# Queries of all rows in one pass of 512 columns, and weights requested behind the tiles of x

## Chip, cores and metric

The kernel runs on the 8 cores of one Trainium2 chip. Each core takes 512 rows of the input and needs nothing from the others. The time is that of the slowest core, in microseconds (us) on the device.

## Reference

A gated cross-attention block is followed by a gated feed-forward block whose three matrix products first round both operands to blocks of 16 in a 4-bit grid. What is computed per row of `x` (2 x 2048 rows of 512):

```
x = x + tanh(g_xattn) * attention(layernorm(x), ctx)       # 16 heads of 32, 128 keys, masked
    with q = layernorm(x) @ w_q.T, k = ctx @ w_k.T, v = ctx @ w_v.T, then softmax, @ v, @ w_o.T
x = x + tanh(g_ffn) * ffn(layernorm(x))
    ffn(y) = fp4(silu(fp4(y) @ fp4(w_gate).T) * (fp4(y) @ fp4(w_up).T)) @ fp4(w_down).T
```

`w_gate` and `w_up` are 1408 x 512, `w_down` is 512 x 1408. `fp4` scales each block of 16 by its largest absolute value over 6 and rounds it to the grid 0, 0.5, 1, 1.5, 2, 3, 4, 6.

## Kernel before

Every core holds 4 tiles (NT = 4) of 128 rows. Each engine's program is a list of stages written out by hand in `SP_ORDER`, `PE_ORDER`, `ACT_ORDER`, `DVE_ORDER` and `POOL_ORDER`; `turn_x*3` means the next three tiles of stage `turn_x`. Within an engine the stages run strictly in that order, and semaphores tie the engines together.

The start works as follows. SP requests the four tiles of x (L419), each 256 KB, the query weights `wq` (L431, 1 MB), the other projection weights, and the 20 chunks of feed-forward weights (L411, 512 KB each for the first). All go through one queue, in the order of `SP_ORDER`. DVE takes the statistics of each tile of x as it lands (L828, L832), POOL turns the variance into a reciprocal root (L477, L479), DVE normalises the tile (L836), PE transposes it in four matmuls against the identity (`turn_x`, L386), and ACT copies the result from PSUM to `xt` (L710).

`query(j)` multiplies one 128-column part of `wq` with one tile of rows: 16 calls of 4 matmuls, 128 x 128 in f32, where tile t needs only its own `xt_copy`. The profile has two records for each f32 matmul (128 for these 64). Tile t fills PSUM bank t, and `q_copy(t)` (L714) moves it to `q`, scaled. Then come the keys (`key`, L553), the scores (L576 adds the mask, L581), the softmax's exponentials (L759), the transposes of the probabilities, the product with `v`, and `project_out` (L635, 128x512 in f32).

The feed-forward weights run through a pipeline of their own: load, largest value per block (`w_peaks`, L277 on DVE), sizes, inverse, division (L318 on POOL), rounding by a magic number through PSUM (L328 on ACT, L335 and L342 on DVE), rescaling (L498) and a split in two f16 halves (L750, L502), then a transposing DMA (`turn`, L416). Three raw chunks fit at once, so `load_w(k)` waits for the division of chunk k - 3.

`gate_up` (L664) works through 12 slots, three groups of hidden units by four tiles, two calls each. `h` of a slot goes through the same rounding (`gated` L918, peaks, inverse, division L318, rounding, rescaling L350), is transposed (`turn_h`) and multiplied with the down weights (`down`, L692). Downs 0 to 7 all use one PSUM bank, X_BANK, so `down(i)` waits until `add_down(i - 1)` (L950 on DVE) has emptied it:

```
elif i < LAST:
    pe.wait_ge(added, i)
```

Of the kernel before, what the change touches and what calls it, by code (L numbers as in the profile page):

```python
# [19 lines left out]
P = 128  # L20
D = 512
DC = D // P
# [49 lines left out]
x*3 load wq x load gates load*2 mask wk ctx wv load*2 wo turn load*2 turn load turn*2 load turn load turn load*2 turn*2 load  # L72
turn*2 load*2 turn load turn*3 load*3 turn*6
"""
PE_ORDER = """
turn_x*3 query*5 turn_x query*9 key*2 query*2 key*2 scores value turn_p*4 scores sum_p weigh_v spread_inverses turn_p*2
project_out turn_p project_out turn_p scores sum_p weigh_v turn_p spread_inverses turn_p*3 project_out*2 scores sum_p weigh_v
spread_inverses turn_p project_out turn_p*2 project_out turn_p turn_fx weigh_v sum_p gate_up spread_inverses turn_fx gate_up
project_out*2 gate_up turn_fx gate_up*3 turn_fx turn_h gate_up*6 turn_h down gate_up*2 turn_h down gate_up*2 turn_h down
# [5 lines left out]
w_scale*3 w_magic exps*4 p_copy*4 v_copy w_hi w_magic exps*2 o_copy w_hi exps p_copy*2 exps p_copy w_magic p_copy w_scale ffn_x  # L85
w_hi exps*2 o_copy exps*2 w_magic ffn_square x_sizes p_copy*4 w_hi x_magic ffn_x w_hi exps o_copy w_magic exps*2 p_copy x_sizes
exps w_scale p_copy*3 x_magic fx_hi ffn_x o_copy ffn_square x_sizes w_magic ffn_square w_hi silu w_sizes w_scale x_magic fx_hi
w_sizes w_scale w_magic w_hi h_sizes ffn_x fx_hi x_sizes w_scale h_magic silu ffn_square x_magic w_hi w_magic fx_hi w_sizes silu
h_sizes h_hi w_sizes w_scale h_magic w_magic silu w_hi h_sizes*2 silu w_sizes h_magic w_sizes silu w_magic h_sizes h_hi w_scale
h_magic w_hi w_scale w_hi w_scale w_magic w_sizes silu h_magic h_hi h_sizes w_hi w_magic*2 h_sizes silu w_hi w_scale h_hi silu  # L90
w_sizes h_magic w_scale h_sizes w_hi h_magic w_sizes*2 h_hi w_scale w_magic silu w_magic h_hi h_sizes w_hi h_magic h_sizes h_hi
w_hi w_magic silu h_magic*2 w_scale h_sizes silu w_magic w_hi w_scale h_hi w_hi h_sizes h_hi h_magic*2 h_hi*3
# [3 lines left out]
w_peaks x_normal w_peaks w_invert w_raise w_invert w_round w_peaks w_raise w_round w_invert mask_bias w_peaks w_raise gate_scale  # L96
w_peaks w_round w_invert maxima*4 w_raise w_invert w_round w_peaks*2 maxima*2 inverses w_invert maxima attention_out w_raise
maxima w_round w_peaks attention_residual w_raise w_invert maxima*3 inverses maxima w_round attention_out x_peaks w_raise
x_invert w_round w_invert attention_residual w_peaks x_raise maxima inverses x_round maxima attention_out maxima*2 x_peaks
w_raise x_invert w_round w_invert attention_residual w_peaks fx_lo x_raise x_peaks x_round inverses x_invert w_raise  # L100
attention_out w_round w_peaks x_raise x_round fx_lo gated w_invert h_peaks attention_residual w_raise h_invert x_peaks w_round
fx_lo x_invert h_raise h_round gated x_raise x_round w_invert w_peaks*2 h_peaks fx_lo w_raise h_invert w_round w_invert h_raise
gated h_round w_invert h_peaks w_raise gated h_peaks h_invert w_peaks h_invert w_round gated w_peaks h_raise h_round h_lo
w_invert w_raise h_peaks w_round add_down h_raise h_lo gated w_peaks h_round h_peaks h_invert w_raise w_round w_invert*2 h_raise
h_lo h_round add_down gated w_raise w_round h_peaks h_invert w_raise h_invert w_round w_peaks gated h_peaks w_peaks h_lo h_raise
add_down w_peaks h_invert h_round gated h_peaks h_raise h_round h_lo w_invert*2 w_raise add_down w_round w_invert gated w_raise
w_round h_lo h_peaks h_raise h_round h_invert h_lo w_raise h_invert w_round add_down gated h_raise h_round h_peaks h_raise
h_round add_down w_raise w_round h_lo h_invert gated h_peaks add_down h_invert h_lo h_raise h_round h_raise add_down h_lo
h_round h_lo add_down*2 h_lo add_down*2
"""  # L110
POOL_ORDER = """
x_root*3 w_sizes w_divide x_root w_sizes*2 w_divide*2 w_sizes w_rescale*2 w_lo w_divide w_sizes*2 w_lo w_divide w_rescale
w_divide w_sizes w_rescale w_lo w_sizes w_lo w_rescale w_divide*2 w_lo w_sizes w_rescale ffn_rstd x_divide w_rescale w_lo
w_divide w_lo x_rescale w_sizes x_divide w_rescale w_divide ffn_rstd x_rescale ffn_rstd x_divide w_lo w_rescale x_rescale w_lo
h_divide w_divide x_divide w_rescale x_rescale h_rescale w_lo w_divide h_divide w_rescale ffn_rstd w_divide w_lo h_divide*2
w_rescale h_rescale*2 w_divide*2 w_rescale w_lo*2 h_divide w_rescale w_divide w_lo h_rescale*2 w_rescale w_divide h_divide w_lo
w_rescale h_divide w_lo h_rescale h_divide w_divide h_rescale w_rescale w_divide w_rescale w_lo h_rescale h_divide*2 w_divide
w_lo h_rescale w_rescale w_lo w_rescale w_lo h_divide*2 h_rescale*3
# [13 lines left out]
def flamingo_rows(nc, x, ctx_t, mask, gates, proj, w_all, out):  # L132
# [19 lines left out]
    with ExitStack() as top:  # L152
# [250 lines left out]
        with nc.Block() as block:  # L403
            @block.sync
            def _(sp):
                def load_w(k):
                    units, width = CHUNKS[k][3:5]
                    if k >= RAW:
                        sp.wait_ge(wqu["divided"], k - RAW + 1)
                    n = units * width  # L410
                    sp.dma_start(w_raw[:, k % RAW, 0:n], w_all[:, chunk_col[k]:chunk_col[k] + n]).then_inc(w_loaded[k % RAW], 16)  # L411
# [18 lines left out]
                def load_wq(_):  # L430
                    sp.dma_start(wq, proj[:, 0]).then_inc(wq_loaded, 16)  # L431
# [90 lines left out]
            def _(pe):  # L522
# [9 lines left out]
                def query(j):  # L532

                    t, m = divmod(j, DC)
                    if j == 0:
                        pe.wait_ge(wq_loaded, 16)
                    if m == 0:
                        pe.wait_ge(x_copied, t + 1)
                    part, rows = slice(m * P, (m + 1) * P), slice(t * P, (t + 1) * P)
                    for c in range(DC):  # L540
                        last = nc.tensor.matmul(ps[:, t, part], wq[:, c, part], xt[:, c, rows], start=(c == 0), stop=(c == DC - 1))  # L541
                    if m == DC - 1:
                        last.then_inc(q_done, 1)
# [479 lines left out]
```

## Time and profile before

| | us |
|---|---|
| median of 3 runs (207.33 to 207.78) | 207.72 |
| the profiled execution | 206.46 |
| its span on the slowest core, core 1 | 204.7 |
| spans of cores 0, 2, 3 | 204.0, 204.5, 203.9 |
| spans of cores 4 to 7 | 179.9 to 181.8 |
| PE busy on core 1 | 187.2 |
| DVE, POOL, ACT busy on core 1 | 151.2, 144.4, 117.8 |

The span runs from the first to the last instruction of a core. What lies between it and the 206.46 us is outside the instructions. Cores 0 to 3 are one die, cores 4 to 7 the other. Busy matmuls are pipelined and overlap slightly, so the busy time of PE is a little more than the array's own work.

### The profile page before, as it was taken

The numbers are of one execution on the slowest core, as the hardware profiler recorded it, in microseconds if no ns is written. First come the engines' busy times: TensorE is split into PE (matmuls) and PEld (weight loads), VectorE is DVE, ScalarE is ACT, GpSimd is POOL, SyncE is SP. The second block draws the span as 40 slices with busy tenths as digits, with TensorE's granted clock in tenths as the row PEclk, the third lists the DMA queues.
The fourth block names the chain that finished last, engine by engine and source line by source line (L and its number), as shares of the span: only waits on it lengthen the run. The fifth ranks groups of instructions, "written<-read, shape, count | busy, mean of one in ns | idle before, by whom it ended". The sixth has DMA issues, their size and how long they took to land.

```text
span 204.7 us, 3518 instructions; the slowest of 8 cores (179.9 to 204.7 us)
## 1 busy us (share of the span) xinstructions
PE 187.2 (91%) x1192; PEld 111.8 (55%) x1192; DVE 151.2 (74%) x227; ACT 117.8 (58%) x273; POOL 144.4 (71%) x134
## 2 busy tenths in 40 slices
PE   0089999899999999999999899999999999999893
PEld 0079999468667485664444344444444555555451
DVE  2479938496869789788796794959697567777852
ACT  2015561599979989799573763474552664553310
POOL 4186993958689896779698599497969367766410
PEclk9999888888888888888888888888888888899999
DMA  6996999673763664094142827016252350622122
GB/s 81 245 365 189 285 298 353 148 195 111 122 136 100 157 42 115 4 206 76 27 97 57 156 69 188 2 38 111 58 118 70 71 102 0 42 40 40 38 101 104
DMA packets 39489, 24.34 MB, mean 119 GB/s; under 512 B 35120, under 2 KB 35632, under 8 KB 38960
## 3 DMA queue, kind: packets, MB, share of 16 engines
q1 hardware_dynamic: 39472, 24.12, 50.7%
q8 instruction: 9, 0.15, 0.3%
q14 instruction: 8, 0.07, 0.1%
HBM read 14.42 MB, written 1.05 MB: 76 GB/s over the span
## 4 chain that ended last, share of the span: by engine, by line
PE 87%; DMA 4%; ACT 3%; DVE 3%; issue 1%; SPq 1%; ACTq 0%
PE ps L664 34%; PE ps L692 15%; PE ps L635 8%; PE ps L541 8%; PE ps L386 7%; DMA w_raw<-w_all_dram 4%; PE ps L581 3%; PE ps L576 2%; PE ps L563 2%; PE ps L553 2%; ACT probabilities L759 2%; PE ps L615 2%; PE ps L601 2%; PE ps L623 1%; DVE neg_max L867 1%
## 5 line engine op out<-in xcount | busy, mean ns | idle before, releaser
L664 PE MATMUL ps<-wgu,fx_hi 128*128 128x512 f16 (+1 forms) x192 | 62.6, 413 | 0.9 <-DVE fx_lo L903 0.9
L502 POOL TENSOR_TENSOR w_halves<-w_level,w_halves 128x1024 f16<-128x1024 f32 (+2 forms) x20 | 36.0, 1800 | 8.1 <-ACT w_halves L750 7.9
L664 PE MATMUL ps<-wgu,fx_lo 128*128 128x512 f16 (+1 forms) x96 | 39.6, 413 | 0.0
L318 POOL TENSOR_TENSOR w_value<-w_raw,w_inverse 128x1024 f32<-128x1024 f32 (+2 forms) x20 | 32.5, 1626 | 5.9 <-DVE w_inverse L311 5.1
L498 POOL TENSOR_TENSOR w_level<-w_level,w_scale 128x1024 f32<-128x1024 f32 (+2 forms) x20 | 32.5, 1627 | 5.4 <-DVE w_level L342 5.1
L664 PEld LDWEIGHTS ps<-wgu,fx_hi 128*128 128x128 f16 x192 | 20.6, 108 | 25.8 <-issue 19.7
L692 PE MATMUL ps<-wd,projections 128*128 128x512 f16 x132 | 33.3, 406 | 0.6 <-DVE x L950 0.6
L386 PE MATMUL ps<-ident,probabilities 128*128 128x128 f32 x124 | 21.5, 314 | 11.2 <-DVE probabilities L836 10.9
L328 ACT ACTIVATE ps<-w_value 128x1024 f32<-128x1024 f32 (+2 forms) x20 | 17.6, 880 | 18.0 <-DVE w_level L342 9.2
L386 PEld LDWEIGHTS ps<-ident,probabilities 128*128 128x128 f32 x124 | 17.5, 161 | 17.8 <-issue 14.1
L277 DVE TENSOR_REDUCE w_peak<-w_raw 128x64 f32<-128x1024 f32 (+2 forms) x20 | 20.2, 1018 | 4.3 <-DMA w_raw<-w_all_dram 4.2
L692 PEld LDWEIGHTS ps<-wd,projections 128*128 128x128 f16 x132 | 13.5, 103 | 16.1 <-issue 8.8
L335 DVE SCALAR_TENSOR_TENSOR w_level<-ps,w_value 128x1024 f32<-128x1024 f32 (+2 forms) x20 | 20.5, 1024 | 1.9 <-ACT ps L328 1.8
L750 ACT ACTIVATE w_halves<-w_level 128x1024 f16<-128x1024 f32 (+2 forms) x20 | 18.0, 902 | 4.7 <-POOL w_level L498 4.7
L342 DVE SCALAR_TENSOR_TENSOR w_level<-ps,w_level 128x1024 f32<-128x1024 f32 (+2 forms) x20 | 20.1, 1007 | 0.2
L759 ACT ACTIVATE probabilities<-ps,neg_max 128x128 f32<-128x128 f32 x64 | 17.8, 403 | 2.5 <-DVE neg_max L867 2.3
L635 PE MATMUL ps<-projections 128*128 128x512 f32 x32 | 18.1, 705 | 0.3 <-DVE projections L885 0.3
L541 PE MATMUL ps<-probabilities,projections 128*128 128x128 f32 x128 | 17.4, 304 | 0.0
L664 PEld LDWEIGHTS ps<-wgu,fx_lo 128*128 128x128 f16 x96 | 10.4, 108 | 12.6 <-issue 9.8
L541 PEld LDWEIGHTS ps<-probabilities,projections 128*128 128x128 f32 x128 | 17.1, 220 | 0.1
L318 POOL TENSOR_TENSOR probabilities<-probabilities,h_inverse 128x512 f32<-128x512 f32 (+1 forms) x12 | 11.8, 984 | 6.4 <-DVE h_inverse L311 6.4
L350 POOL TENSOR_TENSOR probabilities<-probabilities,h_upper 128x512 f32<-128x512 f32 (+1 forms) x12 | 11.7, 984 | 6.2 <-DVE probabilities L342 6.2
(88 smaller groups left out, 272.3 us busy)
## 6 DMA issues: line engine op xcount, KB each, us to landing
w_raw<-w_all_dram SPq DMA_DIRECT2D x14, 512.0 KB, 4.9
projections<-proj_dram SPq DMA_DIRECT2D x2, 1024.0 KB, 11.5
early<-proj_dram SPq DMA_DIRECT2D x2, 1024.0 KB, 11.0
x<-x_dram SPq DMA_DIRECT2D x4, 256.0 KB, 7.1
out_dram<-xn SPq DMA_DIRECT2D x4, 256.0 KB, 2.3
w_raw<-w_all_dram SPq DMA_DIRECT2D x4, 192.0 KB, 2.9
w_raw<-w_all_dram SPq DMA_DIRECT2D x2, 256.0 KB, 3.5
context<-mask_dram SPq DMA_DIRECT2D x1, 256.0 KB, 6.2
```

Of the source, the lines that this page charges most:

```text
L277: nc.vector.tensor_reduce(qu["peak"][:, k % 2, 0:nb], blocked(src, n), AX, ALU.max, apply_absolute_value=True).then_inc(qu["peaked"], 1)
L318: nc.gpsimd.tensor_tensor(blocked(qu["value"][:, k % 2], n), blocked(src, n), per_block(qu["inverse"][:, k % DEPTH], n), ALU.mult).then_in ...
L335: nc.vector.scalar_tensor_tensor(out=qu["level"][:, k % 2, 0:n], in0=magic[:, 0:n], scalar=MAGIC_BASE, in1=qu["value"][:, k % 2, 0:n], op0 ...
L342: nc.vector.scalar_tensor_tensor(out=level, in0=magic[:, 0:n], scalar=MAGIC_BASE, in1=level, op0=ALU.max, op1=ALU.subtract).then_inc(qu["r ...
L386: last = nc.tensor.transpose(ps[:, bank, c * P:(c + 1) * P], src[:, c * P:(c + 1) * P], ident[:])
L498: nc.gpsimd.tensor_tensor(level, level, per_block(w_scale[:, k % DEPTH], n), ALU.mult).then_inc(wqu["scaled"], 1)
L502: nc.gpsimd.tensor_tensor(w_half(k, 1), w_final(k), w_half(k, 0), ALU.subtract).then_inc(w_split, 1)
L541: last = nc.tensor.matmul(ps[:, t, part], wq[:, c, part], xt[:, c, rows], start=(c == 0), stop=(c == DC - 1))
L635: last = nc.tensor.matmul(ps[:, X_BANK, :], ot[t % 2][:, c, :], wo[:, c, :], start=(c == 0), stop=(c == DC - 1))
L664: last = nc.tensor.matmul(ps[:, 2 * (i % 2) + side, 0:n * P], a[:, t, c, :], wgu[:, side, u0:u0 + n, c, part], start=(c == 0 and first), s ...
L692: last = nc.tensor.matmul(down_bank(i), a[:, t, u0 + u, :], units[:, :, u, part], start=(u == 0 and a is ht_hi and part == 0), stop=(u == ...
L759: last = nc.scalar.activation(prob[:, r, c * KEYS:(c + 1) * KEYS], ps[:, r, c * KEYS:(c + 1) * KEYS], ACT.Exp, bias=neg_max[:, t % 2, hd:h ...
```

## The change

`query(m)` now multiplies one 128-column part of `wq` with all 512 rows at once: 4 calls of 4 matmuls, 128 x 512, into bank m. It therefore waits for all four `xt_copy`. `q_copy(m)` moves bank m. SP requests all four tiles of x and the gates before any weights, and holds the request for `wq` until tile 0 of x has landed and the one for chunk 0 until tile 1 has landed. All five orders are new.

```diff
 SP_ORDER
-x*3 load wq x load gates load*2 mask wk ctx wv load*2 wo turn load*2 turn load turn*2 ...
+x*2 gates x*2 wq load*2 ctx load wk mask load*3 wv turn load*2 turn wo load turn*2 ...
 PE_ORDER (start)
-turn_x*3 query*5 turn_x query*9 key*2 query*2 key*2 scores value ...
+turn_x*4 query*4 key*4 scores value ...
 PE_ORDER (from the first gate_up of group 1 on)
-... turn_fx turn_h gate_up*6 turn_h down gate_up*2 turn_h down gate_up*2 turn_h down
-gate_up*4 turn_h down turn_h gate_up*2 turn_h down gate_up down turn_h gate_up down turn_h down turn_h down turn_h down turn_h
-down*2
+... turn_fx turn_h gate_up*4 turn_h gate_up down gate_up turn_h gate_up*2 down gate_up*2 turn_h down gate_up*6 turn_h down
+turn_h gate_up down turn_h down turn_h down gate_up turn_h down turn_h down turn_h down turn_h down*2
 ACT_ORDER (start)
-xt_copy w_magic xt_copy gates_tanh w_scale xt_copy w_scale*2 w_magic xt_copy q_copy*2 w_hi w_magic q_copy w_hi q_copy k_copy
+gates_tanh xt_copy*4 w_scale*2 w_magic w_scale q_copy w_magic q_copy w_hi w_scale*2 q_copy*2 w_magic k_copy
 DVE_ORDER (start)
-constants x_statistics x_aggregate x_statistics*2 x_normal x_aggregate*2 w_peaks x_normal*2 w_invert x_statistics x_aggregate
+x_statistics x_aggregate x_statistics x_normal x_aggregate x_statistics x_aggregate x_statistics x_aggregate x_normal gate_scale
+x_normal*2 w_peaks w_invert w_peaks*2 w_invert*2 w_raise w_round w_peaks w_raise w_peaks w_round w_invert constants w_invert
 DVE_ORDER (end)
-... add_down w_raise w_round h_lo h_invert gated h_peaks add_down h_invert h_lo h_raise h_round h_raise add_down h_lo
-h_round h_lo add_down*2 h_lo add_down*2
+... h_round add_down w_raise w_round h_peaks add_down h_lo h_invert gated h_peaks h_raise h_lo h_round h_invert add_down h_lo
+h_raise h_round h_lo add_down*2 h_lo add_down*2
 POOL_ORDER (start)
-x_root*3 w_sizes w_divide x_root w_sizes*2 w_divide*2 w_sizes w_rescale*2 w_lo ...
+x_root*4 w_sizes w_divide w_sizes*2 w_divide*2 w_rescale w_sizes*2 w_lo w_rescale ...

 load_w(k)
+                    if k == 0:
+                        sp.wait_ge(x_loaded[1], 16)
                     if k >= RAW:
                         sp.wait_ge(wqu["divided"], k - RAW + 1)
 load_wq(_)
+                    sp.wait_ge(x_loaded[0], 16)
                     sp.dma_start(wq, proj[:, 0]).then_inc(wq_loaded, 16)
 query
-                def query(j):
-                    t, m = divmod(j, DC)
-                    if j == 0:
-                        pe.wait_ge(wq_loaded, 16)
-                    if m == 0:
-                        pe.wait_ge(x_copied, t + 1)
-                    part, rows = slice(m * P, (m + 1) * P), slice(t * P, (t + 1) * P)
-                    for c in range(DC):
-                        last = nc.tensor.matmul(ps[:, t, part], wq[:, c, part], xt[:, c, rows], ...)
-                    if m == DC - 1:
-                        last.then_inc(q_done, 1)
+                def query(m):
+                    if m == 0:
+                        pe.wait_ge(wq_loaded, 16)
+                        pe.wait_ge(x_copied, NT)
+                    part = slice(m * P, (m + 1) * P)
+                    for c in range(DC):
+                        last = nc.tensor.matmul(ps[:, m, 0:ROWS], wq[:, c, part], xt[:, c, :], ...)
+                    last.then_inc(q_done, 1)
 q_copy
-                def q_copy(t):
-                    act.wait_ge(q_done, t + 1)
-                    nc.scalar.activation(q[:, :, t * P:(t + 1) * P], in_chunks(t), ACT.Copy, scale=Q_SCALE).then_inc(q_copied, 1)
+                def q_copy(m):
+                    act.wait_ge(q_done, m + 1)
+                    nc.scalar.activation(q[:, m, :], ps[:, m, 0:ROWS], ACT.Copy, scale=Q_SCALE).then_inc(q_copied, 1)
```

## Rows read from the trace of the kernel before

**Rows 1.** The page, core 1: PE busy; PE clock in 40 slices.

```profile
PE 187.2 (91%) x1192; PEld 111.8 (55%) x1192; DVE 151.2 (74%) x227; ACT 117.8 (58%) x273; POOL 144.4 (71%) x134
...
PEclk9999888888888888888888888888888888899999
```

**Rows 2.** All cores by die: span and granted clock.

```profile
die 0 (median of its cores): 204.3 us, clock 0.851
die 1 (median of its cores): 181.1 us, clock 0.998
```

**Rows 3.** Waits of PE, core 1: total, times, longest, in us.

```profile
PE ps L386 <- DVE probabilities L836: 10.9, 2, 10.2
PE ps L664 <- DVE fx_lo L903: 0.9, 1, 0.9
PE ps L576 <- ACT k_t L718: 0.9, 1, 0.9
PE ps L692 <- DVE x L950: 0.6, 1, 0.6
```

**Rows 4.** Timeline, core 1, start: us, length, instruction, idle before.

```profile
8.14 1.42 DVE L828 BATCH_NORM_STATS2 stats<-x 128x6 f32<-128x512 f32 x2 [2.60 <-DMA x<-x_dram]
9.48 0.53 DVE L836 TENSOR_SCALAR probabilities<-x,moments,rstd 128x512 f32<-128x512 f32 x1
...
10.29 1.22 DVE L277 TENSOR_REDUCE w_peak<-w_raw 128x64 f32<-128x1024 f32 x1
...
11.28 0.60 ACT L710 ACTIVATE probabilities<-ps 128x512 f32<-128x512 f32 x1 [9.27 <-PE ps L386]
...
11.42 1.18 DVE L836 TENSOR_SCALAR probabilities<-x,moments,rstd 128x512 f32<-128x512 f32 x2
...
12.01 1.97 PE L386 MATMUL ps<-ident,probabilities 128*128 128x128 f32 x8 [0.77 <-DVE probabilities L836]
...
14.34 0.69 DVE L828 BATCH_NORM_STATS2 stats<-x 128x6 f32<-128x512 f32 x1 [1.06 <-DMA x<-x_dram]
```

**Rows 5.** Chain that ended last, core 1: start, length, what, count.

```profile
19.61 9.60 PE ps L541 x72
...
31.34 2.13 PE ps L541 x16
...
66.75 4.20 PE ps L635 x8
```

**Rows 6.** The same chain view, core 5, whose clock stays at 1.0.

```profile
20.28 8.04 PE ps L541 x72
...
51.90 1.72 PE ps L635 x4
```

**Rows 7.** Timeline, core 0: its second and third tile of x.

```profile
6.44 1.36 DVE L828 BATCH_NORM_STATS2 stats<-x 128x6 f32<-128x512 f32 x2 [1.10 <-DMA x<-x_dram]
```

**Rows 8.** Stretches, core 1: busy time (records) per engine, clock, DMA, GB/s.

```profile
14.00:15.00 1.00, 1.00 (x6) 1.00 (x6) 0.66 (x1) 0.00 (x0) 1.00 (x1) 1.00 1.04 398
...
19.00:20.00 1.00, 1.00 (x10) 1.00 (x9) 1.00 (x2) 0.25 (x1) 0.96 (x1) 0.81 0.94 338
```

**Rows 9.** DMA of core 1, 5 to 6 us, then 10 to 11.

```profile
DMA packets 18, 0.04 MB, mean 37 GB/s; under 512 B 0, under 2 KB 0, under 8 KB 18
...
DMA packets 42, 0.34 MB, mean 344 GB/s; under 512 B 0, under 2 KB 0, under 8 KB 0
```

**Rows 10.** Issue to landing, core 1: tiles of x (L419); wq (L431).

```profile
DMA to landing us min/median/max: 3.9/7.1/11.3
...
DMA to landing us min/median/max: 11.1/11.1/11.1
```

**Rows 11.** Timeline, core 1, the last slot of h.

```profile
186.79 0.62 DVE L918 SCALAR_TENSOR_TENSOR probabilities<-ps,f_rstd,probabilities 128x384 f32<-128x384 f32 x1 [0.19 <-issue]
...
194.60 0.84 POOL L350 TENSOR_TENSOR probabilities<-probabilities,h_upper 128x384 f32<-128x384 f32 x1 [2.17 <-DVE probabilities L342]
...
196.99 0.49 PE L386 MATMUL ps<-ident,probabilities 128*128 128x128 f32 x3
```

More of the change, by code:

```diff
@@ L71 @@
 SP_ORDER = """
-x*3 load wq x load gates load*2 mask wk ctx wv load*2 wo turn load*2 turn load turn*2 load turn load turn load*2 turn*2 load
-turn*2 load*2 turn load turn*3 load*3 turn*6
+x*2 gates x*2 wq load*2 ctx load wk mask load*3 wv turn load*2 turn wo load turn*2 load*2 turn*3 load*2 turn*2 load*2 turn
+load*2 turn*2 load turn*2 load*2 turn*6
 """
 PE_ORDER = """
-turn_x*3 query*5 turn_x query*9 key*2 query*2 key*2 scores value turn_p*4 scores sum_p weigh_v spread_inverses turn_p*2
-project_out turn_p project_out turn_p scores sum_p weigh_v turn_p spread_inverses turn_p*3 project_out*2 scores sum_p weigh_v
@@ L78 @@
-spread_inverses turn_p project_out turn_p*2 project_out turn_p turn_fx weigh_v sum_p gate_up spread_inverses turn_fx gate_up
-project_out*2 gate_up turn_fx gate_up*3 turn_fx turn_h gate_up*6 turn_h down gate_up*2 turn_h down gate_up*2 turn_h down
-gate_up*4 turn_h down turn_h gate_up*2 turn_h down gate_up down turn_h gate_up down turn_h down turn_h down turn_h down turn_h
-down*2
+turn_x*4 query*4 key*4 scores value turn_p*4 scores sum_p weigh_v spread_inverses turn_p*2 project_out turn_p*2 project_out
@@ L82 @@
+scores sum_p weigh_v turn_p spread_inverses turn_p*2 project_out*2 turn_p scores sum_p weigh_v spread_inverses turn_p
+project_out turn_p*3 project_out turn_fx weigh_v sum_p gate_up spread_inverses turn_fx gate_up project_out*2 gate_up turn_fx
+gate_up*3 turn_fx turn_h gate_up*4 turn_h gate_up down gate_up turn_h gate_up*2 down gate_up*2 turn_h down gate_up*6 turn_h down
+turn_h gate_up down turn_h down turn_h down gate_up turn_h down turn_h down turn_h down turn_h down*2
 """
 ACT_ORDER = """
-xt_copy w_magic xt_copy gates_tanh w_scale xt_copy w_scale*2 w_magic xt_copy q_copy*2 w_hi w_magic q_copy w_hi q_copy k_copy
@@ L85 @@
[L85 to L92, printed above, removed]
+gates_tanh xt_copy*4 w_scale*2 w_magic w_scale q_copy w_magic q_copy w_hi w_scale*2 q_copy*2 w_magic k_copy w_hi w_magic exps*4
@@ L100 @@
[L100 to L108, printed above, removed]
@@ new lines @@
+w_raise x_invert w_round w_peaks attention_residual x_raise w_invert maxima*2 inverses x_round maxima attention_out maxima
+w_raise x_peaks w_round x_invert w_invert w_peaks attention_residual x_raise fx_lo x_round x_peaks inverses w_raise x_invert
+w_round attention_out w_invert fx_lo x_raise x_round gated h_peaks w_raise attention_residual h_invert w_peaks x_peaks w_round
+fx_lo x_invert h_raise gated h_round h_peaks x_raise x_round h_invert w_peaks*2 w_invert fx_lo gated w_raise h_peaks w_round
@@ new lines @@
+w_invert*2 h_lo h_invert h_raise gated h_round w_peaks w_raise w_round h_peaks h_raise gated h_round h_lo h_peaks h_invert
+w_raise w_invert h_invert w_round add_down h_raise h_round w_peaks w_raise w_round gated w_peaks h_peaks gated h_peaks
+w_invert*2 h_raise h_round add_down h_lo w_raise h_invert w_peaks w_round h_invert gated w_raise w_peaks w_round w_peaks
+add_down w_invert*2 gated h_raise h_peaks h_round h_peaks w_invert h_raise h_invert h_round h_lo w_raise gated w_round h_peaks
+w_raise w_round h_lo h_raise h_invert h_round add_down h_invert w_raise w_round h_lo h_raise add_down h_round h_lo gated h_raise
```

31 lines of the change are left out of this document (19 added, 12 removed).

## Prediction

> **What bounds the kernel.** I first looked at the dies. Cores 0 to 3 are granted 0.85 of PE's clock on average and take 204.3 us; cores 4 to 7 keep about 1.0 and take 181.1 us [rows 2]. The time is therefore set by the slowed die, and by its core 1. The page's clock line shows where: full speed for the first slices, 0.8 from there, full speed again in the last five [rows 1]. On core 1 the clock falls to 0.81 at about 19 us [rows 8].
>
> Then the page. PE is busy 187.2 of 204.7 us, and its waits add up to little more than the start: 10.9 us for the first normalised tiles, and after that 0.9 for `fx_lo`, 0.9 for `k_copy`, 0.6 for `add_down` and three smaller ones, about 3.2 us in all [rows 1, 3]. So from 12.0 us to the end, core 1 is a queue of PE work with some 3 us of holes. Three things can move the time: when PE starts, how much array time the queries take, and holes that the new orders open or close.
>
> **Array time of the queries.** Removed: 128 records of 128 columns. Added: 32 records of 512 columns. On core 1, under the lowered clock, 72 records of the old form take 9.60 us, 0.133 each, and the last 16 take 2.13 us, the same [rows 5]. The 512-column f32 form is not in the old query, but `project_out` has it: 8 records in 4.20 us, 0.525 each [rows 5]. That is 128 x 0.133 = 17.07 against 32 x 0.525 = 16.80, so 0.27 us less. At full clock, core 5 has 8.04 / 72 = 0.112 and 1.72 / 4 = 0.430 [rows 6], so 14.3 against 13.8, 0.5 us less. The old query was already streaming with the weight loads hidden; the wider form gains 0.3 to 0.5 us over the whole phase and no more.
>
> **When the queries can start.** Before, the third turned tile is done at about 13.98 on core 1 (12.01 + 1.97), and tile 0's queries begin right there; tile 3's statistics start only at 14.34 and are no hindrance, since 12 calls come before its own [rows 4]. After, no query runs until tile 3 is turned and copied, so DVE's string of small operations is on the path. I walk it from the landing of tile 1, which is where DVE waits in both versions (8.14 on core 1, [rows 4]).
>
> Prices from [rows 4]: statistics 0.70 (1.42 for two), normalise 0.53 for one and 1.18 for two, 0.2 for an aggregate with its handover, 1.97 for two transposed tiles of 8 records, 0.60 for `xt_copy`. New order: statistics 1, normalise 0, aggregate 1, statistics 2, aggregate 2, statistics 3, aggregate 3, normalise 1, `gate_scale`, normalise 2, normalise 3. Sum: 3 x 0.70 + 3 x 0.2 + 4 x 0.53 + 0.15 = 4.97, so the last normalised tile is there at about 13.1. The peaks of chunk 0 (1.22 us at 10.29, [rows 4]), which before stood ahead of normalise 1, are gone from this place; they pay for tile 3's statistics. Normalise 1 therefore starts near 11.4, as before (11.42). PE turns tile 1 from about 11.9, and tiles 1 to 3 at 0.98 each end at 14.9. The copy of tile 3 adds 0.60 and a handover: the queries start at 15.6. Meanwhile tile 3 of x must have landed by 10.3 (statistics 3). Before, it landed at 3.05 + 11.3 = 14.3, right behind `wq` at 2.58 + 11.1 = 13.7 [rows 10]. After, it follows tile 2, and 256 KB at the 344 GB/s of that time [rows 9] are 0.8 us: about 9. `wq` then takes another 3.1 us and is there by 12.5, so neither transfer is on the path.
>
> **The sum for the query phase on core 1.** Before: the chain's last query record ends at 33.48; the first 16 key records (2.13 us) lie between the queries, so without them the phase would end at 31.35 [rows 5]. This includes turning tile 3. After: from 15.6 to 19.0 at full clock, 3.4 / 0.430 = 7.9 records; the other 24.1 at 0.525 take 12.65 us; with 0.2 for the last record's drain that is 31.85. So 0.5 us later, although the array has less to do. Starting 1.6 us later costs 1.6; the wide form gives back 0.3 to 0.4; the fourth turn, now ahead of the start, gives back about 0.5; the rest is the slow beginning. Of that: from 14 to 15 us core 1 starts only 6 records a us, against 10 from 19 to 20 at 0.81 [rows 8]. This is the lower of PE's two levels, 1.2 GHz, after a first stretch of idle and transposes. Before, it hit some ten query records; after, it hits transposes mostly, and I take it as over by 15.6. If it lasts to 17, as it may, 0.7 us are added.
>
> The other cores differ in how early tile 1 lands. On core 0 it is at 6.44 [rows 7], 1.7 us earlier, and the same walk puts its queries at 13.9. There the old queries, beginning at some 12.3, ran longer at 1.2 GHz and so lose less by being put off: I take 0. For core 1, which sets the time, it is 0.5.
>
> **Keys, scores, attention.** Keys now follow all queries, the same 32 records. The wait for `k_copy` (0.9 us, [rows 3]) stays, as the scores still follow the last key. `q_copy` 3 (some 0.6 us, as `xt_copy`) is hidden by 32 x 0.133 = 4.3 us of keys. Cost: nothing. `w_magic` 2 now stands before `k_copy` on ACT; if its input were late, `k_copy` and the scores would wait, by one instruction of some 1.2 us at most (the longest in [rows 4]).
>
> **Feed-forward weights.** Chunk 0 now follows `wq` and lands at about 14, and its peaks, formerly at 10.29 [rows 4], come some 3.5 us later. POOL, which carries most of this pipeline, is busy 144.4 of 204.7 us and has room to catch up. At 66.75 PE still projects the attention [rows 5], the first `gate_up` comes behind that, and none of the waits of PE in [rows 3] is for these weights. Cost: nothing; the cover is the attention, and without it all 3.5 us would show.
>
> **The tail.** All of downs 4 to 7 share X_BANK. Before, a `gate_up` lay between downs 4 and 5 and between 5 and 6; only down 7 waited, 0.6 us behind a turn of three records [rows 3], so the handover of the bank takes 0.6 + 3 x 0.11 = 0.93 us. After, the order is down 4, turn, down 5, turn, down 6, `gate_up`, down 7. Two handovers are now covered only by a turn of four records (0.45 to 0.53 us), two holes of 0.40 to 0.48, and the old one closes: 0.85 - 0.6 = 0.25, say 0.3 us more. The last `gate_up` now has one down less (2.6 us) behind it before the last turn. Slot 11's chain runs from 186.79, when `gated` starts, to 195.44, when the rescale ends, and its turn is at 196.99 [rows 11]: 1.5 us to spare, against 2.6 - 0.6 = 2.0 us less cover. That would be a hole of 0.5, but in the old order the chain waited in DVE behind `add_down` 6 and 7 and other work (POOL idles 2.17 before the last rescale, [rows 11]), and the new order puts `h_peaks` 11 and `h_raise` 11 closer. I take 0, and 0.5 as the bound.
>
> **Sum.** 0.5 (queries) + 0.3 (tail) = 0.8 us on core 1 as it was here; on core 0 it is 0 + 0.3. Which core is slowest depends on how early x lands in an execution, so I take 0.5 us, near the middle. The query term's bounds are -1.7 (tile 1 as early as on core 0, below) and 1.2 (0.5 with the longer slow stretch). The profiled execution took 206.46 us for a span of 204.7; the median of the runs shown is 207.72, 1.26 above it. I forecast 207.72 + 0.5 = 208.2 us.
>
> **Rivals.** (A) The forecast: queries start about 1.6 us later on core 1, wide form wins back a part, tail 0.3 worse. 207.6 to 209.0.
>
> (B) On the other side: holding the weights back makes tile 1 land earlier. It was requested at 1.2 and landed at 8.1 on core 1 but at 6.4 on core 0 [rows 4, 7], and from 5 to 6 us the 16 engines moved only 18 packets, against 42 four times as large from 10 to 11 us [rows 9]. If requests that are queued behind x cause this, tile 1 comes up to 1.7 us earlier and the queries start at 13.9: 0.5 - 1.7 = -1.2 on core 1, with the tail -0.9; part of the gain goes back in a longer stretch at 1.2 GHz, so 207.0. It decides from about 1 us earlier on. Against it: x 3 and `wq` landed in the order of their requests [rows 10], and the packets of those microseconds are of 2 KB, the size of x's rows, so nothing else was being moved. The Trainium skill (DMA: Bandwidth & Descriptors, section Queues, rings and completion order) says that an engine consumes the descriptors of one ring in ring order; by that rule requests behind x take nothing from it, B gives nothing, and the time stays at 208.2. The order of landing agrees with it.
>
> (C) The new orders close holes: of the 3.2 us of waits [rows 3] perhaps 1.2 in the attention and at `fx_lo`. With A's 0.5 that gives 207.0. Little speaks for it: `turn_fx` 3, `turn_h` 0, `gate_up` 6 follow each other as before.
>
> (D) The new orders open a hole: PE waits for `turn_h` 1, now after four calls of `gate_up` rather than six, or for a late chunk: 1 to 2.5 us, 209.2 to 210.7. No `turn_h` is among the waits before [rows 3].
>
> (E) Nothing moves: late start, wide form and holes cancel, 207.3 to 208.1.
>
> **Numbers.** A 0.42, B 0.25, C 0.08, D 0.14, E 0.11. The likeliest is A, at 208.2. What can be told from no change is 0.2%, 0.42 us. Of A, 0.15 falls within it (up to 208.1) and 0.27 above. Faster: B and C, 0.33. Same: 0.15 + E, 0.26. Slower: 0.27 + D, 0.41. The range from 206.2 (B with C's holes) to 209.8 (D's middle) leaves out 1 to 2 in 10.
>
> **What would show it.** In the trace after: tile 1's statistics on core 1 near 8.1 (B: under 7); the last `turn_x` ending at 14 to 15 and the first query 0.6 to 0.7 behind it; 32 query records of 0.53 under the lowered clock and 0.43 at full; 0.9 us before the scores; two waits for `add_down` of 0.4 to 0.5 each near the end and none at down 7. I would be wrong if x lands much earlier, if the 1.2 GHz stretch moves with the new start by some us, if the lowered clock begins or ends elsewhere (3 us of it are worth 0.6), or if the waits of PE show `turn_h` or `gate_up` where they showed none.

## The result, and the profile after

The changed kernel takes 208.98 us (median of 6 runs, 208.54 to 209.42), the kernel before, run beside it, 207.62 us (6 runs, 207.24 to 207.96). The ratio is 1.0058, with a 95% interval of 1.004 to 1.0076: slower by 1.36 us. The forecast was 208.2. In some executions pairs of cores, or all of them, keep the full clock, on one of the chips used below in most executions of the kernel before (184.93 us there), so a ratio with its interval compares executions in like condition, and where none is given there were too few of them.

The profiled execution of the changed kernel took 208.6 us for a span of 206.8 on core 5. It is 2.1 us longer than the profiled one of the kernel before (206.46), more than the medians differ. The page, core 5, answers to [rows 1]; under it the two dies, answering to [rows 2].

```profile
PE 189.5 (92%) x1096; PEld 102.9 (50%) x1096; DVE 150.3 (73%) x227; ACT 118.5 (57%) x273; POOL 144.2 (70%) x134
...
PEclk9999988888888888888888888888888888889999
```

```profile
die 0 (median of its cores): 205.2 us, clock 0.853
die 1 (median of its cores): 206.6 us, clock 0.853
```

PE has 96 records less and is busy 2.3 us longer: its work was done more slowly, it did not wait more. The waits of PE on core 5 (us in total, times, longest), answering to [rows 3], say the same.

```profile
PE ps L385 <- DVE probabilities L835: 9.5, 2, 8.6
PE ps L663 <- DVE fx_lo L902: 0.9, 1, 0.9
PE ps L575 <- ACT k_t L717: 0.9, 1, 0.9
PE ps L691 <- DVE x L949: 0.8, 2, 0.4
PE ps L541 <- ACT probabilities L709: 0.8, 1, 0.8
PE ps L634 <- DVE projections L884: 0.6, 2, 0.3
```

The start waits 1.4 us less; `fx_lo` and `k_copy` are unchanged; `add_down` has two holes of 0.4 in place of one of 0.6. From the first query on, the gaps of PE add up to 3.20 us on core 5 and to 3.15 us on core 1 before (gaps of 0.15 us and more, added up from both timelines). There is one new wait, 0.8 us ahead of the first query. The timeline of core 5 around it (start, length, instruction, idle before in brackets), answering to [rows 4]:

```profile
7.29 0.69 DVE L827 BATCH_NORM_STATS2 stats<-x 128x6 f32<-128x512 f32 x1 [2.44 <-DMA x<-x_dram]
...
10.63 2.98 PE L385 MATMUL ps<-ident,probabilities 128*128 128x128 f32 x12 [0.97 <-DVE probabilities L835]
10.65 1.22 DVE L835 TENSOR_SCALAR probabilities<-x,moments,rstd 128x512 f32<-128x512 f32 x2
...
13.65 0.60 ACT L709 ACTIVATE probabilities<-ps 128x512 f32<-128x512 f32 x1 [0.41 <-PE ps L385]
...
14.39 18.07 PE L541 MATMUL ps<-probabilities,projections 128*128 128x512 f32 x32 [0.78 <-ACT probabilities L709]
```

The 32 query records take 18.07 us, where the forecast had 16.25 (15.6 to 31.85). Core 1 in the same execution had the same instructions and the same hole of 0.78 us in front, and took 15.27 us.

```profile
14.29 15.27 PE L541 MATMUL ps<-probabilities,projections 128*128 128x512 f32 x32 [0.78 <-ACT probabilities L709]
```

The stretches of core 5 (busy time and records of each engine, granted clock, DMA share, GB/s) show what differs: how many query records start in a microsecond.

```profile
15.00:16.00 1.00, 1.00 (x2) 0.34 (x1) 0.41 (x2) 0.24 (x1) 0.47 (x1) 1.00 1.09 381
16.00:17.00 1.00, 1.00 (x2) 0.34 (x1) 1.00 (x2) 0.02 (x1) 0.60 (x1) 1.00 0.99 305
...
21.00:22.00 1.00, 1.00 (x4) 0.40 (x3) 0.96 (x2) 0.49 (x1) 1.00 (x2) 1.00 1.05 391
...
26.00:27.00 1.00, 1.00 (x3) 0.43 (x2) 1.00 (x2) 0.89 (x2) 0.23 (x2) 0.81 0.91 315
```

A record starts every 0.85 us up to 20.3 us and every 0.43 after it, which are the two levels, 1.2 and 2.4 GHz; from 25.2 the granted clock is 0.81 and a record takes 0.525. In this slow stretch the clock column stands at 1.00, so the level has to be read from the rate of the records (in later stretches the column does show it, see the last section). I call "loss" what the query records in that stretch took beyond their time at full clock. On core 5 it is seven records and 2.86 us. Over the eight cores it was 0.41 to 1.63 us before, 1.00 on average, and it is 0 on core 1 and 1.82 to 3.00 on the other seven after, 2.17 on average. The stretch ended between 14.1 and 16.7 us before, and between 17.7 and 20.3 us after.

The old queries on core 1, for the account below, with the turn of tile 3 between them:

```profile
13.78 5.30 PE L541 MATMUL ps<-probabilities,projections 128*128 128x128 f32 x40
18.91 0.69 PE L386 MATMUL ps<-ident,probabilities 128*128 128x128 f32 x4
19.43 9.78 PE L541 MATMUL ps<-probabilities,projections 128*128 128x128 f32 x72
```

**The account**, slowest core of each profile, core 1 before against core 5 after. The scores start at 36.50 and at 37.63, 1.13 later. That is: queries start 0.61 later (13.78, 14.39); the fourth turn no longer lies between them, -0.5 (18.91 to 19.43); the slow stretch costs 2.86 in place of 0.41, +2.45; the fall to 0.81 comes at 25.2 and not at 18.9, which gives 6.3 x (1 - 0.81) = 1.20 back; the wide form, -0.27 by the prediction's estimate. Sum 1.09. The attention from there to the first `gate_up` is 0.22 shorter. From the first `gate_up` to PE's end it is 0.91 longer, and the clock accounts for it: it rises again at 186.8 and not at 181.8, 5.0 x (1 - 0.81) = 0.95, beside 0.2 for the holes of the tail, so this part comes out to a few tenths. PE ends at 203.2 against 201.4, 1.8 later.

### The profile page after: what moved, and what is told of

Read it like the earlier page. It is cut to its first block, busy times and chain, and to the rows that moved or that the text cites. A ratio compares the mean times of both kernels' runs of the same rounds, so it can differ in the third digit from the quotient of the medians.

```text
span 206.8 us, 3326 instructions; the slowest of 8 cores (203.6 to 206.8 us)
## 1 busy us (share of the span) xinstructions
PE 189.5 (92%) x1096; PEld 102.9 (50%) x1096; DVE 150.3 (73%) x227; ACT 118.5 (57%) x273; POOL 144.2 (70%) x134
## 4 chain that ended last, share of the span: by engine, by line
PE 84%; DVE 5%; ACT 4%; DMA 3%; issue 2%; SPq 0%; ACTq 0%; DVEq 0%
PE ps L663 33%; PE ps L691 16%; PE ps L541 9%; PE ps L634 8%; PE ps L385 7%; DMA x<-x_dram 3%; ACT probabilities L758 2%; PE ps L562 2%; PE ps L552 2%; PE ps L580 2%; PE ps L575 2%; PE ps L614 1%; PE ps L600 1%; DVE stats L827 1%; PE ps L622 1%
## 5 line engine op out<-in xcount | busy, mean ns | idle before, releaser
L385 PEld LDWEIGHTS ps<-ident,probabilities 128*128 128x128 f32 x124 | 17.7, 163 | 15.9 <-issue 11.8
L327 ACT ACTIVATE ps<-w_value 128x1024 f32<-128x1024 f32 (+2 forms) x20 | 17.7, 883 | 9.6 <-DVE probabilities L341 6.2
L541 PE MATMUL ps<-probabilities,projections 128*128 128x512 f32 x32 | 18.1, 735 | 0.8 <-ACT probabilities L709 0.8
L814 ACT ACTIVATE projections<-ps 128x512 f16<-128x512 f32 (+1 forms) x12 | 6.7, 559 | 16.2 <-PE ps L385 16.2
```

The lines of the kernel that those rows point to most:

```text
L385: last = nc.tensor.transpose(ps[:, bank, c * P:(c + 1) * P], src[:, c * P:(c + 1) * P], ident[:])
L541: last = nc.tensor.matmul(ps[:, m, 0:ROWS], wq[:, c, part], xt[:, c, :], start=(c == 0), stop=(c == DC - 1))
```

## The experiments

Theory 1: PE's pause ahead of the queries (it has turned all tiles and waits for the last copy, while the old kernel had queries to run) prolongs its stretch at 1.2 GHz, and that is the loss. Its rivals: the wide form itself brings the slow stretch; the new orders of the rest cost the time; the later start does. There are twelve runs, in three groups; each group shares a chip and its runs of the kernel before.

**A bridge over the pause.** Four matmuls of the identity into an unused bank follow the last turn. Nothing that is computed changes.

```diff
+                def spin(n):
+                    for _ in range(n):
+                        nc.tensor.transpose(ps[:, 3, 0:P], ident[:], ident[:])
...
                     turn_tile(x_bank(t), prob[:, t], DC).then_inc(x_turned, 1)
+                    spin({3: 4}.get(t, 0))
```

> The kernel after, with four transposes of the identity into an unused part of bank 3 right behind the fourth turn of x, so that PE is not idle for 0.8 us before the first query. Nothing else changes. Theory 1 (the pause ahead of the queries keeps PE at its lower level, 1.2 GHz, until 18 to 20 us, some 4 to 6 query records at 0.85 instead of 0.43 us): the lower level ends about 3 us sooner, most records run at 0.43 from the first on, and the time falls by 1 to 2 us, to 207.0 to 208.0. Theory 2 (the new orders of the rest, not the start, cost the 1.4 us): no change, 208.9 to 209.1. Theory 3 (the level depends on how long PE has been at work, not on the pause): at most 0.3 us less.

Measured: 207.56 us (median of 12) against 207.41 (30 runs); ratio 1.0002, 0.9986 to 1.0019, which doesn't touch the interval of the changed kernel. This is theory 1's expectation. PE's timeline on its core 5:

```profile
10.13 2.98 PE L385 MATMUL ps<-ident,probabilities 128*128 128x128 f32 x12 [0.93 <-DVE probabilities L842]
12.90 1.02 PE L529 MATMUL ps<-ident 128*128 128x128 f32 x4
13.89 15.38 PE L548 MATMUL ps<-probabilities,projections 128*128 128x512 f32 x32
```

The queries start where they would have started anyway, and take 15.4 us. The loss is 0.56 us on average over the cores, 1.26 at most. Four useless matmuls in a hole of 0.8 us removed the whole slowdown: the later start alone doesn't bring it.

**The bridge, and PE busy from the beginning.** 32 such matmuls ahead of the first turn, 8 behind it, 5 behind the last.

```diff
+                spin(32)
...
+                    spin({0: 8, 3: 5}.get(t, 0))
```

> The kernel after, with 32 transposes of the identity into bank 3 ahead of the first turn of x (from about 1.5 to 7 us, while x is still on its way), 8 between the first and the second turn and 5 behind the fourth, so that PE is busy without a pause from 1.5 us on. Theory 1: PE is at 2.4 GHz before the first real turn; turns take half (0.5 instead of 1.0 us), all query records run at 0.43 until the lowered clock sets in, and 2.5 to 3.5 us are won: 205.5 to 206.5. Theory 2: the queries are hidden from this, 208.5 to 209. If the lowered clock of 0.81 sets in as much earlier as PE starts earlier, up to 1 us of it goes back.

Measured: 205.68 us (median of 12), ratio 0.9926, 0.9901 to 0.995. This is what theory 1 expected. Seven of eight cores have no slow query record at all.

**The same in the kernel before**, with 32 and 8 (`spin({0: 8}.get(t, 0))`).

> The kernel before, with the same 32 transposes ahead of the first turn and 8 behind it. Here the queries begin as soon as wq lands and the lower level hits only 4 to 16 records of 0.11 extra each (0.4 to 1.7 us). Theory 1: 0.5 to 1.5 us faster, 206.1 to 207.1, thus less than half of what the kernel after gains. Theory 2: no change.

Measured: 206.05 us (median of 12), without an interval; 206.05 / 207.41 is 0.993, as expected. The loss is 0.1 to 0.2 on seven cores and 0.85 on core 7. So the old kernel also had a slow beginning to give back, 1.00 on average, and the changed one more of it; the profile shows this, the time only suggests it.

**The narrow form behind the last tile.** All of the change, but queries of 128 columns as before.

```diff
-turn_x*4 query*4 key*4 ...
+turn_x*4 query*16 key*4 ...
...
-                        last = nc.tensor.matmul(ps[:, m, 0:ROWS], wq[:, c, part], xt[:, c, :], ...)
+                        last = nc.tensor.matmul(ps[:, t, part], wq[:, c, part], xt[:, c, rows], ...)
```

> The kernel after with the query in its old form, 64 matmuls of 128 columns, bank by tile and copied by tile, but all behind the fourth turned tile as in the new order. The form alone: 128 records at 0.112 or 0.133 against 32 at 0.43 or 0.525 should cost 0.3 to 0.5 us, so 209.3 to 209.5. If the wide form itself holds PE at the lower level longer (theory 4: it issues fewer instructions and weight loads), the narrow form leaves that level sooner and is faster by 1 to 2 us, 207 to 208.

Measured: 208.40 us (median of 7), ratio 1.0061, 1.0032 to 1.0091, from three executions. The changed kernel had 1.0058 on its own chip and did not run on this one; neither expectation came, 209.3 to 209.5 for the form's own cost or 207 to 208 for theory 4. Seven of its eight cores have the slow stretch. On its core 7 all 128 records take 18.03 us, with a loss of 2.43:

```profile
13.65 18.03 PE L543 MATMUL ps<-probabilities,projections 128*128 128x128 f32 x128 [0.78 <-ACT probabilities L712]
```

The slow stretch is there without the width, and the width is worth nothing that can be measured. That rival falls.

**Each half of the change.** The new start with the old orders from the keys on, and the old start with the new ones. Both were timed on the chip that mostly keeps the full clock.

The four orders behind the start are exchanged; of `PE_ORDER`, against the changed kernel and against the kernel before:

```diff
-turn_x*4 query*4 key*4 scores value turn_p*4 scores sum_p weigh_v spread_inverses turn_p*2 project_out turn_p*2 project_out
+turn_x*4 query*4 key*4 scores value turn_p*4 scores sum_p weigh_v spread_inverses turn_p*2 project_out turn_p project_out
...
-turn_x*3 query*5 turn_x query*9 key*2 query*2 key*2 ... spread_inverses turn_p*2 project_out turn_p project_out ...
+turn_x*3 query*5 turn_x query*9 key*2 query*2 key*2 ... spread_inverses turn_p*2 project_out turn_p*2 project_out ...
```

> The kernel after up to the first scores (wide queries, held requests, new orders), and from there on every engine in the order of the kernel before. Theory 1 (the start with its longer stretch at 1.2 GHz costs it all): as slow as the kernel after, 0.5 to 0.7% over before, 208.4 to 208.9. Theory 2 (the new orders of the rest cost it, in the tail 0.3 us and more elsewhere): 0 to 0.3% over before.

> The kernel before up to the first scores, and from there on every engine in the new order. Theory 1: within 0.2% of before, with the two short waits for add_down in the tail (0.8 in place of 0.6 us) made up elsewhere, as the idle time of PE after the first query is 3.2 us in both traces. Theory 2: 0.4 to 0.7% slower.

Measured: the new start took 206.98 us (median of 8). Each of these executions had at least one pair of cores lowered (the profiled one from 68.6 us on), which only one of the kernel before had, at 205.55 us, so this run decides nothing. The new rest took 186.52 us (median of 5) against 184.93: ratio 1.0093, 1.0076 to 1.011. That is 1.6 us where theory 1 expected no change and theory 2 0.4 to 0.7%: both missed. At full clock, then, the orders do cost time. The waits of PE on core 0 of that kernel, and then on core 5 of the kernel before, whose clock also stays at 1.0:

```profile
PE ps L389 <- DVE probabilities L839: 11.6, 2, 10.5
PE ps L389 <- ACT probabilities L762: 1.9, 4, 0.6
PE ps L695 <- DVE x L953: 1.0, 2, 0.5
...
PE ps L638 <- DVE projections L888: 0.9, 2, 0.5
PE ps L626 <- DVE inv_den L878: 0.8, 2, 0.4
```

```profile
PE ps L623 <- DVE inv_den L875: 0.7, 3, 0.3
PE ps L692 <- DVE x L950: 0.6, 1, 0.6
PE ps L386 <- ACT probabilities L768: 0.5, 1, 0.5
PE ps L635 <- DVE projections L885: 0.4, 1, 0.4
```

The exponentials (L762, `exps`) are waited for four times, 1.9 us. PE's gaps of 0.15 us and more behind the first query add up to 6.5 to 7.6 us, against 4.5 on three of the four full-clock cores before and 4.8 on the fourth. With PE at 0.81 the other engines keep up, and the same orders leave gaps of 3.2 us in either kernel.

**Weights not held back.** The changed kernel without SP's two waits; the order of the requests stays.

```diff
                     if k == 0:
-                        sp.wait_ge(x_loaded[1], 16)
...
                 def load_wq(_):
-                    sp.wait_ge(x_loaded[0], 16)
```

> The kernel after without the two waits of SP: wq and chunk 0 are requested right behind the four tiles of x, as early as SP can. Theory A (one ring is served in order, the holding back gives nothing): tile 1 lands as in the kernel after, wq a little sooner, time within 0.2% of the kernel after. Theory B (requests behind x slow it down): tile 1 lands up to 1 us later and the time is up to 1 us more than that of the kernel after.

Measured: 187.62 us (median of 4) on the chip at full clock, ratio 1.0143, 1.0123 to 1.0164. Tile 1 landed at 7.8 to 8.35 us on the four cores where it came last. The changed kernel itself had not run there, so the last group decides.

**A pause put into the kernel before.** Its first query waits for the division of chunk 0, which it doesn't need.

```diff
                     if j == 0:
                         pe.wait_ge(wq_loaded, 16)
+                        pe.wait_ge(wqu["divided"], 1)
```

> The kernel before, whose first query also waits for the division of chunk 0 (done at 13.7 to 15.3 us), so that PE pauses for 1.3 us between the third turn and the first query. Nothing else changes. Theory 1 (a pause ahead of the queries keeps PE at 1.2 GHz): the lower level ends 2 to 3 us later and the time grows by clearly more than the pause, 2 to 3 us, to 209.4 to 210.4. Theory 3 (the level ends after a fixed time from PE's first work, whatever pauses): the late start alone, 1.3 us at most, 208.0 to 208.7.

Measured: ratio 1.0118, 1.0088 to 1.0147, which is 2.2 us, from two runs at full clock (186.51 and 187.43). On core 5 the hole is 1.23 us (PE's timeline of this kernel, then of the kernel before on its core 5):

```profile
11.22 1.97 PE L386 MATMUL ps<-ident,probabilities 128*128 128x128 f32 x8 [1.88 <-DVE probabilities L837]
14.41 7.06 PE L542 MATMUL ps<-probabilities,projections 128*128 128x128 f32 x40 [1.23 <-issue]
```

```profile
12.00 1.97 PE L386 MATMUL ps<-ident,probabilities 128*128 128x128 f32 x8 [0.72 <-DVE probabilities L836]
13.76 6.09 PE L541 MATMUL ps<-probabilities,projections 128*128 128x128 f32 x40
```

The first 40 records take 7.06 us and not 6.09. Over the cores the slow stretch lasts to 16.5 to 20.1 us, and the loss is 1.77 us on average. The pause costs its own length and 0.8 us more. The start alone would have cost 1.4 us at most, so this is theory 1 in the kernel before, with nothing else of the change, though on two executions only.

**All on one chip, at the lowered clock.** The changed kernel again, the same without the held loads, the new start with the old rest, and the last with PE kept busy.

> The changed kernel once more, beside its variants on one chip. Theory 1 (the longer stretch at 1.2 GHz, following the pause of TensorE ahead of the queries, is the whole loss where the cores work at the lowered clock; at full clock the new orders of the rest cost a further 1.6 us): on a chip whose cores run at the lowered clock 1.005 to 1.008 of before, on one at full clock 1.013 to 1.018. Rival (the two losses are the same one, seen in two conditions): 1.005 to 1.008 in both.

> The changed kernel with SP no longer waiting for tiles of x ahead of the query weights and chunk 0. If holding these transfers back brings tile 1 earlier on the cores where it lands last (it landed at 7.8 to 8.35 us on four cores without the wait and at 7.3 at the latest with it), this kernel is 0.3 to 1.0 us slower than the changed kernel beside it (ratio between the two 1.002 to 1.005) and its tile 1 again lands past 7.8 us on some cores. If holding back does nothing, both agree within 0.2%, and tile 1 lands as early in either.

> The changed start (held loads, all queries behind the last tile, 512 columns) with the orders of before for all that follows. If the new orders cost nothing at the lowered clock it agrees with the changed kernel within 0.2% there; if they cost 1.6 us at full clock, it is 0.8% below the changed kernel on cores at full clock. The rival (the orders of the rest cost the same in both conditions): 0.8% below in either, or 0 in either.

> The changed start and the old orders of the rest, and TensorE turning its identity matrix 32 times ahead of the first tile, 8 times after it and 5 times after the last tile, into a bank that nothing reads. Theory 1: the stretch of queries at 1.2 GHz is gone (loss below 0.3 us on most cores), the time is 1.5 to 3 us below before at the lowered clock, 204.6 to 206.0 of 207.6, and at full clock 0.3 to 2 us below. Rival (the gain of the spinning kernels was that of the chip's condition, or the lowered stretch begins earlier and takes it back): within 0.2% of before.

| kernel | us (median, executions compared) | ratio to before, 95% | mean loss of the queries in the profile, us |
|---|---|---|---|
| before | 207.68 (14) | 1 | 1.00 (first profile) |
| after, again | 208.69 (5) | 1.0047, 1.0030 to 1.0064 | 2.20 |
| not held back | 209.34 (4) | 1.0084, 1.0063 to 1.0105 | 0.88 |
| new start, old rest | 208.81 (5) | 1.0054, 1.0035 to 1.0073 | 1.87 |
| the same, PE kept busy | 205.57 (5) | 0.9911, 0.9890 to 0.9932 | 0.00 |

The loss is that of one execution each, and the time is set by the slowest core: the kernel that doesn't hold back lost 0.88 us in the mean, but 2.25 on core 4, which ended last. The new orders of the rest are worth nothing here: 208.81 and 208.69 have intervals that overlap almost wholly. Three stretches of idle PE filled with useless matmuls are worth 3.2 us, 208.81 to 205.57. PE's timeline on core 5 of the last kernel:

```profile
4.77 2.76 PE L532 MATMUL ps<-ident 128*128 128x128 f32 x17
...
10.85 1.17 PE L388 MATMUL ps<-ident,probabilities 128*128 128x128 f32 x8 [1.00 <-DVE probabilities L845]
12.37 0.66 PE L388 MATMUL ps<-ident,probabilities 128*128 128x128 f32 x4 [0.35 <-DVE probabilities L845]
12.86 0.71 PE L532 MATMUL ps<-ident 128*128 128x128 f32 x5
13.80 15.70 PE L551 MATMUL ps<-probabilities,projections 128*128 128x512 f32 x32 [0.23 <-ACT probabilities L719]
```

The turns too run at 2.4 GHz now, 8 in 1.17 us where 12 took 2.98, so the queries start half a microsecond sooner on the core of each pair that gets x last (14.05 against 14.59 on average). On those cores the loss was 2.3 us.

The price of the slow stretch can be taken from many cores. Over the 38 core executions at 0.81 of the changed kernel (twice), the bridge, the busy start and the kernel that doesn't hold back, a least-squares fit gives PE's end = 186.9 + 0.96 x start of the queries + 0.88 x loss, with a scatter of 0.42 us. A microsecond of loss is 0.9 us at the end. The 1.2 us by which the mean loss grew are therefore 1.0 us of the 1.36. The rest is estimated: the queries start 0.86 us later in the mean (13.99 against 13.13), of which the turn that no longer lies between them takes 0.5 back; the tail costs 0.2 and the wide form saves 0.3. That makes about 1.3 in all.

**What holding back does.** In every profile one core of each pair (0 and 1, 2 and 3, and so on) gets tile 1 later than its partner. On these later cores it lands at 8.30 us on average in the four profiles of kernels with the old start (7.65 to 8.68), at 7.81 with the new order and no waits (two profiles, 7.22 to 8.35), and at 7.29 with the waits (eight profiles, 6.66 to 7.99). One such row of a kernel that doesn't hold back, core 2 in the last group, and one of the changed kernel again, core 0:

```profile
7.80 0.69 DVE L824 BATCH_NORM_STATS2 stats<-x 128x6 f32<-128x512 f32 x1 [2.12 <-DMA x<-x_dram]
```

```profile
7.27 0.69 DVE L827 BATCH_NORM_STATS2 stats<-x 128x6 f32<-128x512 f32 x1 [2.17 <-DMA x<-x_dram]
```

So holding back and the new order bring the later cores about 1.0 us together, roughly half each. In the last group the time agrees in sign (209.34 against 208.69, 0.65 us), but the intervals of the two ratios meet at their ends and in the profiled executions the two kernels drew different losses, so its effect on the time is likely, not shown. That requests behind x delay x on the partner core would explain why only one core of a pair suffers. The Trainium skill (HBM Reference, section Specifications (TRN2)) says that the two cores of a domain share its bandwidth; no run here separates this from other causes, as none stopped the requests of one core alone.

## Why the prediction was right and where it failed

**What bounds the kernel**: right. The cores at 0.81 set the time, and the change acts only by the start of the queries, their array time and the holes.

**Array time**: the terms were right in size. Records of the wide form take 0.43 us at full clock and 0.525 at 0.81. The narrow kernel shows that the 0.3 us at 0.81 can't be seen in the time.

**Start of the queries**: the walk was right, the landing was not. Forecast 15.6 on core 1, 13.9 on a core with an early tile 1. Measured 12.9 to 14.4 on the eight cores. On core 5 the walk from the landing of tile 1 to the first query took 7.10 us, forecast 7.46: the last normalised tile is there 4.58 us after the landing, forecast 4.97. The other 0.85 us came from the landing itself, 7.29 where 8.14 was assumed. This is rival B's mechanism, and I had argued against it from the order of landing within one core; it needs only that the late tile comes earlier, and it did. B's time, 207.0, did not come, since what it gave went into the slow stretch. By the rule of ring order that the prediction cites from the Trainium skill (DMA: Bandwidth & Descriptors, section Queues, rings and completion order), requests behind x take nothing from x; the landing on the later cores, 0.5 us earlier where the requests are held, speaks for an effect that this rule doesn't exclude, one between cores.

**The slow beginning**: this is the step that failed. The prediction said "I take it as over by 15.6. If it lasts to 17, as it may, 0.7 us are added." It lasted to 17.7 to 20.3 us on seven cores. The term was 0, with 0.7 as its bound; it measured 2.86 us on core 5, and 1.2 us more than before in the mean. Nor had it hit "some ten query records" before: on core 1 the loss of 0.41 us is that of about four. The mechanism was named ("if the 1.2 GHz stretch moves with the new start by some us"), but I treated the stretch as something with a fixed place in time that the later start would step out of. It depends on what PE did before: the turns with their gaps, and then a hole of 0.78 us just ahead of the queries that the sum had only as "the copy of tile 3 adds 0.60". The bridge fills that hole and the slowdown is gone; the pause opens one in the kernel before and it is there.

**Keys, scores, attention, feed-forward weights**: nothing, as forecast. The wait for `k_copy` is 0.9 in both, PE waits for no chunk, and the gaps are 3.20 and 3.15 us. C and D, the orders closing or opening holes at the lowered clock, fall with this and with the last group. At full clock the orders cost 1.6 us, which the prediction left out, as it looked only at the cores that set the time.

**The tail**: forecast two holes of 0.40 to 0.48 for one of 0.6. PE's timeline on core 5:

```profile
182.57 3.31 PE L691 MATMUL ps<-wd,projections 128*128 128x512 f16 x12 [0.41 <-DVE x L949]
...
186.81 2.75 PE L691 MATMUL ps<-wd,projections 128*128 128x512 f16 x12 [0.41 <-DVE x L949]
```

Both are 0.41, and slot 11's turn waits for nothing. The cost is 0.2 us, forecast 0.3.

**The sum.** Forecast +0.5, measured +1.36. Forecast A, a little slower, holds in its sign, and the time came within 0.8 us of the forecast, but that is partly luck: two errors stand against each other in it. The queries started about a microsecond earlier than thought, and the slow stretch cost more than that.

## What to carry to other kernels

When a change puts the first long run of matmuls behind a wait, look for the rate at which its first records start: the clock column stood at 1.00 there, and a hole of under a microsecond made the kernel 1.2 us slower than with the hole filled. Where PE would idle ahead of its real work, matmuls of the identity into an unused bank cost nothing that was seen and gave 3.2 us of 208.8 here. The version with the new start, the old orders and a busy PE is 0.9% faster than the kernel before; the kernel before with a busy PE came to 0.7%, so little of that is the new start's own. And orders tuned on cores at one clock should be timed at the other as well.

## What the runs showed of the hardware that I had not expected

**The hole doesn't decide alone.** Core 1 of the changed kernel had the hole of 0.78 us and no slow query record. Of the 16 core executions of the changed kernel, 15 had the slow stretch; of the 8 that don't hold back, in the last group, only 3. What else decides was not found.

**The level of 1.2 GHz comes back after a later hole, and then the clock column shows it.** In five core executions whose first queries ran at full rate (core 0 of the changed kernel with a busy start, cores 3, 5 and 6 of the new start with the old rest in the second group, core 7 of the kernel that doesn't hold back in the last) the column stands at 0.50 for some us between 33 and 42 us. On all five PE had waited 2.1 to 3.2 us ahead of the scores, not for `k_copy` but for the mask bias, which DVE had not yet made. On all other cores of the fourteen profiles that wait is 0.9 us (once 1.65), and none has this stretch. Core 0 of the busy start, timeline and one stretch:

```profile
33.46 1.86 PE L582 MATMUL ps<-bias,ident_b 128*128 128x512 bf16 x4 [2.79 <-DVE bias L847]
35.25 1.88 PE L587 MATMUL ps<-k_t,projections 32*128 32x128 f32 x32
...
34.00:35.00 1.00, 1.00 (x4) 0.15 (x1) 0.96 (x2) 0.00 (x0) 0.36 (x1) 0.50 0.82 81
```

On its core 3 the same two groups follow a wait of 0.89 and take less:

```profile
31.58 1.21 PE L582 MATMUL ps<-bias,ident_b 128*128 128x512 bf16 x4 [0.89 <-ACT k_t L724]
32.72 1.37 PE L587 MATMUL ps<-k_t,projections 32*128 32x128 f32 x32
```

Core 0 started its queries 0.2 us earlier than core 3 (11.75 and 11.98) and ended 2.5 us later. The loss above counts query records alone and misses this, so a faster beginning should come with an earlier mask bias; no run here tried that.

**The stretch at 0.81 has nearly the same length wherever in the first 27 us it begins.** It began between 18.2 and 26.4 us and ended between 180.9 and 186.8, and lasted 159 to 163 us on the lowered cores of before, after, the bridge, the busy starts and the last group (on core 0 of the busy start with the 0.50 stretch in it). Where it began only at 68.6 us it lasted 137 us, to the end of the work. Core 5 of the changed kernel, ahead of its end and behind it:

```profile
185.00:186.00 1.00, 1.00 (x7) 0.59 (x6) 0.18 (x2) 0.50 (x1) 0.08 (x1) 0.81 0.00 0
188.00:189.00 1.00, 1.00 (x7) 0.42 (x5) 0.18 (x1) 0.33 (x1) 0.64 (x1) 1.00 0.00 0
```

PE is fully busy in both, and on to 203 us. A later beginning therefore gives time back early and takes it late, so its place costs next to nothing: 1.20 us against 0.95 in the account above. The Trainium skill (TensorE: Matmul & The Clock Gate, section Seeing it yourself) says of this level that it comes for a whole die and holds while the load lasts. Here both differ: it ended some 16 us before the load did, and it came for pairs. In the profile of the new start with the old rest (last group), cores 0 and 1 took 183.8 and 180.7 us at 1.00, and cores 2 and 3 of the same die 205.5 and 206.7 us at 0.85.
